# Cross attention on one core: scores as Q K^T of single heads, VectorE block transposes, U by 32-row tiles

**Trace summary.** The page is one execution under the profiler, slowest core; times in us unless marked ns, Lnnn a source line. Parts: engine busy times, 40 slices in busy tenths (PEclk is TensorE's granted clock), DMA queues, the critical chain, the costliest instruction groups (busy, mean ns, idle before and its releaser), DMA issues.

```text
span 689.1 us, 12791 instructions
## 1 busy us (share of the span) xinstructions
PE 663.5 (96%) x4156; PEld 467.7 (68%) x4156; DVE 463.6 (67%) x720; ACT 520.8 (76%) x926; POOL 375.5 (54%) x291
## 2 busy tenths in 40 slices
PE   7998999999999999999999999999999999999887
PEld 7865667667766766776676677667667666766666
DVE  2538777676766767676676767767676776767860
ACT  3578887887778788777878877887887788777660
POOL 0416656555664665566466556646655664665551
PEclk9999999999999999999999999999999999999997
DMA  5103231322313132231313323231332323122331
GB/s 145 54 1 85 53 85 45 79 70 69 89 50 84 42 78 70 69 87 50 84 40 75 75 69 84 53 84 38 75 77 69 83 54 84 36 57 62 73 81 47
DMA packets 97702, 46.59 MB, mean 68 GB/s; under 512 B 21840, under 2 KB 97360, under 8 KB 97680
## 3 DMA queue, kind: packets, MB, share of 16 engines
q1 hardware_dynamic: 97104, 45.76, 27.2%
q10 hardware_dynamic: 576, 0.53, 0.3%
HBM read 16.52 MB, written 4.19 MB: 30 GB/s over the span
## 4 chain that ended last, share of the span: by engine, by line
PE 86%; ACT 5%; DVE 4%; issue 2%; DMA 2%; SPq 0%; POOLq 0%; POOL 0%; ACTq 0%; DVEq 0%
PE ps_s L799 17%; PE ps_r L875 14%; PE ps_r L693 10%; PE ps_r L851 8%; PE ps_r L694 8%; PE ps_r L695 8%; PE ps_o L693 5%; PE ps_o L695 5%; PE ps_o L694 5%; ACT h_t L452 2%; DVE ct_lo L587 2%; DVE p_lo L636 1%; DMA c_in<-in_ctx 1%; ACT ct_hi L443 1%; PE ps_r L700 1%
## 5 line engine op out<-in xcount | busy, mean ns | idle before, releaser
L413 POOL TENSOR_TENSOR p_sb<-p_sb,rowinv 128x1024 f32<-128x1024 f32 x64 | 121.7, 1902 | 230.0 <-DVE rowinv L658 230.0
L426 POOL TENSOR_TENSOR u_sb<-u_all,u_sb 96x512 fp32r<-96x512 f32 x128 | 162.0, 1286 | 25.9 <-ACT u_all L482 25.7
L459 ACT ACTIVATE g_sb<-ps_r 128x512 f32<-128x512 f32 x240 | 142.7, 600 | 40.0 <-PE ps_r L695 33.7
L474 ACT ACTIVATE u_sb<-ps_r 96x512 fp32r<-96x512 f32 x256 | 132.7, 593 | 20.4 <-PE ps_r L875 20.3
L799 PE MATMUL ps_s<-g_sb,h_t 128*64 128x512 f32 x512 | 124.0, 605 | 0.4 <-ACT h_t L452 0.4
L467 ACT ACTIVATE p_hi<-ps_r 128x512 fp32r<-128x512 f32 x128 | 69.6, 595 | 72.5 <-PE ps_r L851 72.5
L693 PE MATMUL ps_o<-u_sb,b_hi 128*128 128x256 f32 (+1 forms) x396 | 122.1, 308 | 0.8 <-DMA u_sb<-u_sb 0.8
L636 DVE TENSOR_TENSOR p_lo<-ps_r,p_hi 128x512 fp32r<-128x512 f32 x128 | 82.2, 685 | 58.5 <-ACT p_hi L467 58.5
L695 PE MATMUL ps_o<-u_sb,b_lo 128*128 128x256 f32 (+1 forms) x396 | 112.8, 285 | 0.0
L694 PE MATMUL ps_o<-u_sb,b_hi 128*128 128x256 f32 (+1 forms) x396 | 112.6, 284 | 0.0
L643 DVE TENSOR_TENSOR u_sb<-ps_r,u_sb 96x512 fp32r<-96x512 f32 x128 | 82.0, 680 | 42.6 <-ACT u_sb L474 42.4
(11 more groups left out here) (84 smaller groups left out, 912.3 us busy)
## 6 DMA issues: line engine op xcount, KB each, us to landing
u_sb<-u_sb SPq DMA_DIRECT2D x192, 128.0 KB, 2.4
c_in<-in_ctx SPq DMA_DIRECT2D x32, 192.0 KB, 3.4
x_in<-in_x SPq DMA_DIRECT2D x16, 256.0 KB, 3.0
x_res<-in_x SPq DMA_DIRECT2D x32, 128.0 KB, 2.5
out_x<-x_res SPq DMA_DIRECT2D x32, 128.0 KB, 2.4
g_sb<-in_L_xattn_Wq ACTq DMA_DIRECT2D x1, 512.0 KB, 5.5
g_sb<-in_L_xattn_Wo SPq DMA_DIRECT2D x1, 512.0 KB, 10.1
g_sb<-in_L_xattn_Wk SPq DMA_DIRECT2D x1, 384.0 KB, 5.0
```

The source lines that it names most:

```text
L413: nc.gpsimd.tensor_tensor(probs[:, :, :], probs[:, :, :], rowinv[:, :].unsqueeze(2).to_broadcast([P128, HEADS, NK]), ALU.mult).then_inc(p_ ...
L426: nc.gpsimd.tensor_tensor(u_chunk(u_lo, p, c), u_all[n][:, :].rearrange("p (h q) -> p h q", q=NQ), u_chunk(u_hi, p, c).bitcast(F32), ALU.s ...
L459: nc.scalar.activation(g_sb[(p // GP + 1) % 2][:, HSTEP * (p % GP) + i, :], g_bank(i, step_like(it, p)), ACT.Copy).then_inc(g_out, 1)
L474: nc.scalar.activation(u_chunk(u_hi, p, c), u_bank(c), ACT.Copy).then_inc(u_hi_done, 1)
```

**Timings so far.**

| what | before |
| --- | --- |
| time, median of 3 runs | 687.76 us (685.01 to 696.38) |
| the profiled execution: time, span | 691.06 us, 689.1 us |
| TensorE busy | 663.5 us, 96% |
| VectorE busy | 463.6 us, 67% |
| ScalarE busy | 520.8 us, 76% |
| GpSimd busy | 375.5 us, 54% |
| scores (L799), TensorE busy | 124.0 us, 1.94 per pair |
| transposes of the probabilities (L851), TensorE busy | 67.5 us, 1.05 per pair |
| granted TensorE clock, mean | 0.993 of full |
| chain of waits that ended last | TensorE 86%, ScalarE 5%, VectorE 4% |

**Reference program.**

```python
h = layernorm(x, gamma, beta)                    # x: 128 sequences x 64 rows x 128
Q = (h @ Wq).reshape(B, 64, 16, 64)              # 16 heads of 64
K = (context @ Wk).reshape(B, 64, 16, 64)        # context: 128 x 64 keys x 96
V = (context @ Wv).reshape(B, 64, 16, 64)
attn = softmax(einsum('bihd,bjhd->bhij', Q, K), axis=-1) * 64 ** -0.5
vals = einsum('bhij,bjhd->bihd', attn, V).reshape(B, 64, 1024)
out = x + vals @ Wo + bo
```

**Modification.** A group is two pairs instead of four (256 tokens), a loop body four pairs instead of eight. Q and K of each head are formed by split products and kept; the scores are 32 products of 64 x 64 x 64 per pair, each in a quarter of the array. VectorE transposes the probabilities in 32 x 32 blocks, so U is formed by tiles of 32 rows, four beside each other, from keys that are loaded a second time in blocks of 32. The high part of the transposed probabilities is one ScalarE copy, the low part one GpSimd subtraction. The stages are one step closer: exp and scaling of pair p lie in step p, U's products of pair p - 1 in step p.

```diff
-GP = 4
+GP = 2
+BLK = 32
     # GpSimd
+            def probs_low(it, p):
+                wait(pool, pt_hi_done, it, p, lambda P: P)
+                nc.gpsimd.tensor_tensor(flat(pt_lo), flat(p_t), flat(pt_hi).bitcast(F32), ALU.subtract
+                                        ).then_inc(pt_lo_done, 1)
+            def blocks_low(it, p):
+                buf = p // GP % 2
+                wait(pool, c_hi_done, it, p, lambda P: P // GP + 1)
+                nc.gpsimd.tensor_tensor(flat(c_blk_lo[buf]), flat(c_blk[buf]), flat(c_blk_hi[buf]).bitcast(F32),
+                                        ALU.subtract).then_inc(c_lo_done, 1)
             def step(it, p):
+                if has_queries(like):
+                    queries_low(it, p, lambda P: P // GP + 3, p // GP % 2)
+                if has_u(like):
+                    probs_low(it, p)
+                if p % GP == 0 and like < PAIRS:
+                    blocks_low(it, p)
+                if has_keys(like):
+                    norm_root(it, p, lambda P: P // GP + 3)
+                    norm_ready(it, p, lambda P: P // GP + 3)
+                if has_evict(like):
+                    for c in range(DVE_CHUNKS, CHUNKS):
...
+                        nc.gpsimd.tensor_tensor(u_chunk(u_lo, p, c), ...)   # as before, 96x512
+                if has_keys(like):
+                    norm_scale(p // GP % 2)
+                if has_s(like):
+                    wait(pool, inv_done, it, p, lambda P: P + 1)
+                    probs = p_sb[p % 2]
                     nc.gpsimd.tensor_tensor(probs[:, :, :], probs[:, :, :],
                                             rowinv[:, :].unsqueeze(2).to_broadcast([P128, HEADS, NK]),
                                             ALU.mult).then_inc(p_done, 1)
     # ScalarE
             def step(it, p):
+                if has_evict(like):
+                    u_high(it, p, 0)
+                    u_high(it, p, 1)
+                if has_u(like):
+                    wait(act, p_t_done, it, p, lambda P: P)
+                    wait(act, u_done, it, p, lambda P: CHUNKS * (P - 1))
+                    nc.scalar.activation(flat(pt_hi), flat(p_t), ACT.Copy).then_inc(pt_hi_done, 1)
+                if has_evict(like):
+                    u_high(it, p, 2)
+                if has_keys(like):
+                    keys_high(it, p, lambda P: P // GP + 3, p // GP % 2)
+                if has_queries(like):
+                    queries_all(it, p, lambda P: P // GP + 3, p // GP % 2, ps_x)
+                if has_evict(like):
+                    u_high(it, p, 3)
+                    u_whole(it, p, 2)
+                    u_whole(it, p, 3)
+                if has_s(like):
+                    wait(act, sub_done, it, p, lambda P: P + 1)
+                    nc.scalar.activation(flat(p_sb[p % 2]), flat(p_sb[p % 2]), ACT.Exp).then_inc(exp_done, 1)
...
+                if p % GP == 0 and like < PAIRS:
...
+                    nc.scalar.activation(flat(c_blk_hi[buf]), flat(c_blk[buf]), ACT.Copy).then_inc(c_hi_done, 1)
+                if has_proj(like):
+                    for unit in range(UNITS):
+                        proj(it, p, unit)
     # VectorE
             def step(it, p):
+                if has_u(like):
+                    wait(dve, p_done, it, p, lambda P: P)
+                    wait(dve, pt_lo_done, it, p, lambda P: P - 1)
+                    nc.vector.transpose(p_t[:, :, :, :].rearrange("p b h q -> p h b q"),
+                                        p_sb[(p - 1) % 2][:, :, :].rearrange("p h (b k) -> p h b k", k=BLK)
+                                        ).then_inc(p_t_done, 1)
...         # then rowmax, keys_low or queries_high, residual, subtraction, u_low 0 and 1, norm_aggregate
+                if has_s(like):
+                    wait(dve, exp_done, it, p, lambda P: P + 1)
+                    nc.vector.tensor_reduce(rowsum[:, :], p_sb[p % 2][:, :, :], AX_X, ALU.add).then_inc(sum_done, 1)
...
+                    nc.vector.reciprocal(rowinv[:, :], rowsum[:, :]).then_inc(inv_done, 1)
     # TensorE
             def scores(it, p):
...
+                for c in range(HP):
+                    for par in range(2):
+                        rows = slice(64 * par, 64 * par + 64)
+                        for s in range(2):
+                            tok = slice(p % GP * P128 + s * NQ, p % GP * P128 + s * NQ + NQ)
+                            last = nc.tensor.matmul(ps_s[64 * s:64 * s + 64, par, c * NK:(c + 1) * NK],
+                                                    q_sb[g][rows, c, tok], k_sb[g][rows, c, tok],
+                                                    start=True, stop=True)
             def proj(it, p, unit):           # two heads' pairs of Q or K of the next group: 6 products of 256
...
+                elif unit == 2:
...
+                    wait(pe, sub_done, it, p, lambda P: P + 1)
+                project(proj_bank(unit), unit // 2, 4 * r + 2 * (unit % 2), buf).then_inc(proj_done, 1)
             def u_product(it, p):
+                wait(pe, pt_lo_done, it, p, lambda P: P)
...
+                for b in range(2):
+                    for n, (keys_part, probs) in enumerate(((c_blk_hi, pt_hi), (c_blk_hi, pt_lo), (c_blk_lo, pt_hi))):
+                        for c in range(CHUNKS):
+                            rows = slice(BLK * c, BLK * (c + 1))
+                            last = nc.tensor.matmul(ps_u[0:DC, c, :], keys_part[g][rows, t, b, :], probs[rows, b, :, :],
+                                                    start=(b == 0 and n == 0), stop=(b == 1 and n == 2))
             # order in a step: scores, rows, keys or queries, two quads of B U, four proj, u_product
```

More of the change, by code:

```diff
@@ L41 @@
 PAIRS = SEQS // 2
-GP = 4
-GSEQ = 2 * GP
-GTOK = GSEQ * NK
+GP = 2
 GROUPS = PAIRS // GP
-DTOK = 2 * P128
+GTOK = GP * P128
 BODY = 2 * GP
 ITERS = PAIRS // BODY
+TAIL = 5
 WARM = 8
[L52 to L62, removed]
+UNITS = 4
 QUADS = HEADS // 4
@@ L66, with has_s, has_proj, has_keys @@
 DVE_CHUNKS = 2
[L71 to L93, removed]
+POOL_CHUNKS = CHUNKS - DVE_CHUNKS
+BLK = 32
+def has_s(P):
+    return P < PAIRS
+def has_proj(P):
+    return P // GP + 1 < GROUPS
+def has_keys(P):
+    return P % GP == 0 and P // GP + 2 < GROUPS
+def has_queries(P):
+    return P % GP == 1 and P // GP + 2 < GROUPS
+def has_stats(P):
+    return P % GP == 1 and P // GP + 3 < GROUPS
 def has_u(P):
+    return 1 <= P <= PAIRS
+def has_evict(P):
     return 2 <= P <= PAIRS + 1
 def has_last(P):
-    return 5 <= P <= PAIRS + 4
+    return 4 <= P <= PAIRS + 3
 def has_rows(P):
     return 6 <= P <= PAIRS + 4 and P % 2 == 0
-def g_count(P):
-    return HSTEP * min(P, PAIRS - GP)
-def u_count(P, n):
+def proj_count(P):
+    return UNITS * min(P, PAIRS - GP)
+def pair_count(P, n):
     return n * min(max(P - 2, 0), PAIRS)
@@ L157, in xattn_kernel @@
-        a_lo = sb("a_lo", [DC, HEADS, DQ], F32R)
+        wq_hi = sb("wq_hi", [P128, HP, P128], F32R)
+        wq_lo = sb("wq_lo", [P128, HP, P128], F32R)
+        wk_hi = sb("wk_hi", [DC, HP, P128], F32R)
+        wk_lo = sb("wk_lo", [DC, HP, P128], F32R)
         b_hi = sb("b_hi", [P128, QUADS, 3, DQ], F32R)
         b_lo = sb("b_lo", [P128, QUADS, 3, DQ], F32R)
-        c_in = sb("c_in", [P128, GSEQ, DC])
-        c_hh = [sb(f"c_hh{i}", [P128, GSEQ, DC], F32R) for i in range(2)]
-        c_ll = [sb(f"c_ll{i}", [P128, GSEQ, DC], F32R) for i in range(2)]
@@ L163, in xattn_kernel @@
[L163 to L166, removed]
+        b_fourth = [sb(f"b_fourth{i}", [DC, QUADS, DQ], F32R) for i in range(2)]
+        c_t = [sb(f"c_t{i}", [P128, GP, DC]) for i in range(2)]
+        c_blk = [sb(f"c_blk{i}", [P128, GP, 2, DC]) for i in range(2)]
+        ct_hi = [sb(f"ct_hi{i}", [DC, GTOK], F32R) for i in range(2)]
+        ct_lo = [sb(f"ct_lo{i}", [DC, GTOK], F32R) for i in range(2)]
@@ L167, in xattn_kernel @@
+        h_all = [sb(f"h_all{i}", [DQ, GTOK]) for i in range(2)]
+        h_hi = [sb(f"h_hi{i}", [DQ, GTOK], F32R) for i in range(2)]
+        h_lo = [sb(f"h_lo{i}", [DQ, GTOK], F32R) for i in range(2)]
+        x_in = [sb(f"x_in{i}", [P128, GP, DQ]) for i in range(2)]
         xn = sb("xn", [P128, GP, DQ])
         p_sb = [sb(f"p_sb{i}", [P128, HEADS, NK]) for i in range(2)]
[L169 to L170 removed]
+        p_t = sb("p_t", [P128, 2, HEADS, BLK])
@@ L171, in xattn_kernel @@
+        pt_hi = sb("pt_hi", [P128, 2, HEADS, BLK], F32R)
+        pt_lo = sb("pt_lo", [P128, 2, HEADS, BLK], F32R)
+        c_blk_hi = [sb(f"c_blk_hi{i}", [P128, GP, 2, DC], F32R) for i in range(2)]
+        c_blk_lo = [sb(f"c_blk_lo{i}", [P128, GP, 2, DC], F32R) for i in range(2)]
         x_res = [sb(f"x_res{i}", [P128, 2, DQ]) for i in range(2)]
-        o_t = sb("o_t", [DQ, DTOK])
+        o_t = sb("o_t", [DQ, GTOK])
         rowmax = sb("rowmax", [P128, HEADS])
@@ L245, in step_like, with run @@
         def step_like(it, p):
-            return BODY * it + p if isinstance(it, int) else BODY + p
```

(180 more changed lines are left out.)

699 lines of the change are left out of this document (236 added, 463 removed).

**Estimate beforehand.** The prediction took a ring of waits through GpSimd's scaling, VectorE's transpose and ScalarE's copy to bound the changed kernel: 64 pairs x 13.4 = 858 us, with 35 for fill and drain about 890 us, 80% range 825 to 950.

**Effect.** Change in run time: +25.8%.

| what | after | before |
| --- | --- | --- |
| time, median of 4 runs | 865.27 us (865.20 to 868.71) | 690.06 us (with one run more than in the table ahead of the prediction) |
| ratio, 95% interval | 1.258 [1.249, 1.267] | |
| span of the profiled execution | 863.4 us | 689.1 us |
| TensorE, VectorE, ScalarE, GpSimd busy | 75%, 53%, 60%, 65% | 96%, 67%, 76%, 54% |
| granted TensorE clock, mean | 0.859 | 0.993 |

The account below looks back on a forecast made before the run.

Parts of the forecast that it names:

- That TensorE bounds before and not after: TensorE, busy 81.75 of 82.80 us before, would need about 9 us per pair after and not set the time.
- GpSimd's work, 9.0 us per pair: GpSimd's scaling, low parts of U, probabilities, key blocks and queries, root and row scalings: 9.0 us per pair in all.
- The root: On GpSimd, once per two pairs: claimed to take 1.03 us.
- The transpose like a reduction of the same size: VectorE's block transpose of a pair's probabilities: as long as a reduction over the same 1024 elements, 1.23 us.
- The ring, step by step: Transpose, ScalarE copy, GpSimd subtraction to scaling: scaling ends at 10.2 us (odd), 13.9 (even); pairs take 11.5 and 15.2.
- The wait for ScalarE's late copy of the key blocks: Even steps: GpSimd's low part of the key blocks waits for a copy behind exp, until about 5.8 us.
- Fill and drain: Start and end of the kernel, outside the 64 pairs: 35 us.
- the sum, 893: Whole kernel: 64 x 13.4 = 858 us plus 35 for filling and draining, stated as about 890 us.
- The rival, GpSimd as fast as VectorE on plain subtractions: VectorE and ScalarE then set the time, some 9.6 us per pair, about 650 us; faster by over 2%: 0.03.

**Why the prediction was right.**

The main cause of the outcome: the change put each pair's softmax into a ring in which VectorE's transpose waits for GpSimd's scaling, the last instruction of GpSimd's step, and GpSimd's next step waits, over a ScalarE copy, for the transpose. A pair takes 13.0 us in that ring, where TensorE took 10.15 before. (An even step is one in which GpSimd also treats the key blocks, an odd one that with the queries.) With GpSimd's instructions and one ScalarE copy only put in another order, and the work unchanged, the kernel took 756.07 us instead of 865.27; with the low part of the probabilities on VectorE besides, 699.66 us, against 690 before the change.

- **That TensorE bounds before and not after.** Right. With two of the three parts of each projection product left out, TensorE's busy time fell by 63 us and the kernel's by 6.5. The forecast of about 9 us per pair for it also holds: 8.6 at full clock in the kernel of 699.66 us. What was not foreseen is the clock, 0.859 on average: after 3.4 us almost without work TensorE ran 3.6 us at a granted clock of 0.53, mostly its 1.2 GHz level. It cost little in the changed kernel: with those parts left out it was lower still, 0.787, and the time no longer. With the low part of the probabilities moved to VectorE in the old order it did count: where the clock was 0.78, the row maximum waited 3.05 us for the scores, and 1.34 where it was 0.87.
- **GpSimd's work, 9.0 us per pair.** Measured 17.6 per two pairs, 8.8. The terms: low part of the probabilities 2.39 us (forecast 2.43), key blocks 1.01 (0.9), queries 0.73 (0.65), two row scalings 1.57 (1.59), U's low parts 2.5 (2.57), scaling 1.90. The small subtractions came out about a tenth dearer than in proportion to their elements. The root was taken wrong: 0.71 us against 1.03, as it now handles two columns instead of four, and I took the old time.
- **The transpose like a reduction of the same size.** 1.245 us against the 1.23 taken. The Trainium skill's page Vector Engine (DVE) Microarchitecture Reference (section 3.8) has the 32 x 32 transpose pipelined to one element per cycle and lane; the trace agrees in so far as it took 1.245 us, beside 1.22 for the row sum over as many elements.
- **The ring, step by step.** From the end of a transpose to the end of the scaling: 10.1 us in an odd step (10.2 forecast), 13.3 in an even one (13.9; the terms named for it add up to 13.8). The root is 0.3 us of that difference, and the key blocks started 5.4 us from the transpose's end, not 5.8. The forecast's terms for an odd step (copy, queries, low part of the probabilities, U's low parts, scaling) add up to 8.6 us only; the 1.6 us up to its 10.2 came without a source. The trace shows what they are: GpSimd's first instruction there, on the queries, does not wait for the copy itself but for the queries' high part on VectorE, whose input ScalarE forms behind the copy, and starts 2.7 us after the transpose. From transpose to transpose it was 11.5 and 14.5 us, mean 13.0, against 11.5, 15.2 and 13.4.
- **The wait for ScalarE's late copy of the key blocks, which stands behind exp.** Right that it is there (1.77 us in each even step), too simple as a cause by itself: with this copy alone put first the kernel took 837.42 us, 28 us less and not 32 x 1.77 = 57, since the root right behind then waits for the variance.
- **Fill and drain.** 32 x 26.0 = 832 us for the pairs leave 31 of the span of 863.4, where 35 were taken. 64 pairs forecast 0.4 us too long are 26 us, and with these 4 that is the whole distance between the sum, 893, and the span.
- **The rival, GpSimd as fast as VectorE on plain subtractions,** did not come: 2.39 us against 1.22 for the same subtraction on VectorE.

What the runs corrected is a thing that the prediction never had to price: how far one repair carries. With the scaling moved to VectorE the kernel took 764.46 us where 635 to 690 were expected. A second ring, GpSimd's low parts of U, the DMA of their thirds, TensorE's products at the low clock, the next scores, lay close behind the first: 22.5 us for two pairs on average, against 26.0. That ring is read from the trace; no run opened it.

Why the kernel before did not suffer from the same kind of hand-over is argued, not shown: it also had GpSimd scale the probabilities, and GpSimd waited 230 us in all before doing so, but the scaled probabilities of a pair were used a step later by TensorE, and the next GpSimd instruction did not depend on them. No run put the changed kernel's stages a step further apart.

**What to carry to other kernels.**

When a change shortens the work of the bounding engine, walk once round every engine's queue in program order: an instruction that waits for the last instruction of another engine's step, while that engine's next step waits for it in turn, makes a ring. The length of a ring is the sum of what lies between the waits on both engines, not the maximum. In a ring, order counts as much as amount: independent work belongs behind the instruction that the others wait for. And taking work from an engine that waits elsewhere in the ring gives little (here 150 us of GpSimd's busy time for 1 us), until that wait is gone; then the same move gave 56 us.

**What the runs showed of the hardware.**

- Sixteen heads' scores as 64 x 64 x 64 products, 64 instructions in quarters of the array, took 1.16 us: 18 ns each. A run of eight transposes of 128 columns took 1.09 us before, 136 ns each or 68 for 64 columns, so several of the small ones must run beside each other (an inference from these two times). The products of U by four tiles of 32 rows take as long as by two of 64 rows: a quartet follows the other after 0.23 us, as a couple did before.
- VectorE and GpSimd hold each other up on some pairs of instructions. With the scaling on VectorE (both tensor operands in SBUF) it took 1.49 us on average, and GpSimd's low parts of U at the same time 1.67 instead of 1.28 us each. In an odd step, where GpSimd began first, the scaling took 1.71 us and two low parts 3.50; in an even one, where the scaling began first, 1.23 and 3.12. And in the kernel with the new order the two-column addition of epsilon on VectorE, which falls beside GpSimd's low part of U there, took 0.89 us instead of 0.17. The rows of the two kernels:

```profile
L606 DVE TENSOR_TENSOR p_sb<-p_sb,rowinv 128x1024 f32<-128x1024 f32 x64 | 95.4, 1491 | 2.2
```

```profile
L515 DVE TENSOR_SCALAR var_eps<-meanvar 128x2 f32<-128x2 f32 x32 | 28.6, 894 | 1.1
```

The Trainium skill's page GPSIMD Engine Reference (section 1, Specifications) says that GpSimd's SBUF interfaces are shared with VectorE and that they contend when a VectorE instruction has two SBUF inputs or runs in a two-port mode. The scaling is of the first kind, and the trace agrees; that the small addition is of the second kind no run here shows.
